# Attention's eight pairs of groups: from a loop with a start and a tail to one written-out order

**Profile.** How to read it: one execution, slowest core, us unless ns; L and a number is a source line. 1 busy time by engine, 2 the same in 40 slices (tenths; PEclk the granted TensorE clock), 3 DMA queues, 4 the chain that set the end, 5 groups by cost and what they waited for, 6 DMA issues and landing times. The chain is left out here.

```text
span 2913.7 us, 62120 instructions
## 1 busy us (share of the span) xinstructions
PE 2756.2 (95%) x19826; PEld 1275.8 (44%) x19826; DVE 2175.7 (75%) x4733; ACT 1472.4 (51%) x3234; POOL 1706.5 (59%) x696
## 2 busy tenths in 40 slices
PE   6999999949999999999999999999998799999998
PEld 4555555513444444444443444444443344444443
DVE  7787878668888787787887887877882676667874
ACT  3333333225666566666666666656666333333332
POOL 0333333326889787897887898878988222222222
PEclk9999999969999999999999999999999899999999
DMA  7444443250410221122022112201200333356554
GB/s 258 160 142 148 148 148 119 100 94 15 148 28 25 44 47 17 36 43 43 11 47 44 26 27 44 47 17 37 43 17 8 118 117 103 130 220 216 211 216 177
DMA packets 141473, 264.89 MB, mean 91 GB/s; under 512 B 16945, under 2 KB 58033, under 8 KB 139218
## 3 DMA queue, kind: packets, MB, share of 16 engines
q1 hardware_dynamic: 118098, 210.29, 26.2%
q10 hardware_dynamic: 23040, 50.34, 4.7%
HBM read 152.83 MB, written 107.48 MB: 89 GB/s over the span
## 5 line engine op out<-in xcount | busy, mean ns | idle before, releaser
L1395 ACT ACTIVATE probs<-bank 128x512 f32<-128x512 f32 (+6 forms) x2368 | 969.9, 493 | 474.9 <-PE bank L1554 466.6
L1363 POOL TENSOR_TENSOR added<-probs 128x2048 f32<-128x2048 f32 (+3 forms) x176 | 606.1, 3448 | 209.1 <-ACT probs L1395 193.1
L1445 DVE CUSTOM_DVE_ANT_0 bank<-bank,mask_wide 128x512 f32<-128x512 f32 (+3 forms) x1024 | 579.1, 615 | 186.0 <-PE bank L1528 180.2
L1554 PE MATMUL bank<-q_stack,k_stack 97*128 97x512 f16 (+6 forms) x2368 | 680.3, 327 | 20.7 <-issue 9.0
L1366 POOL TENSOR_TENSOR added<-added,probs 128x2048 f32<-128x2048 f32 (+2 forms) x208 | 664.1, 3193 | 34.5 <-ACT probs L1395 21.0
L1528 PE MATMUL bank<-k_stack,q_stack 96*128 96x512 f16 (+4 forms) x2560 | 634.1, 313 | 34.8 <-DMA v_slot<-v_parts 33.7
L1450 DVE TENSOR_REDUCE partial<-bank 128x1 f32<-128x512 f32 (+2 forms) x896 | 551.3, 662 | 142.4 <-PE bank L1528 141.9
L2118 PE MATMUL bank<-w_first,mats 128*128 128x512 f16 x2304 | 512.5, 381 | 22.9 <-DVE mats L1972 17.5
L1566 PE MATMUL bank<-probs,v_slot 128*32 128x512 f32 (+6 forms) x4736 | 485.8, 498 | 18.6 <-issue 18.2
L1833 POOL TENSOR_TENSOR result<-tile,shared 128x512 f32<-128x512 f32 x128 | 166.9, 1309 | 473.6 <-DVE tile L1983 235.9
L848 POOL TENSOR_TENSOR rotated<-by_cos,by_sin 128x512 f32<-128x512 f32 x80 | 138.4, 1730 | 414.5 <-DVE by_sin L1096 414.5
(11 more groups left out here) (157 smaller groups left out, 3120.6 us busy)
## 6 DMA issues: line engine op xcount, KB each, us to landing
q_stack<-q_parts SPq DMA_DIRECT2D x96, 256.0 KB, 8.9
xin<-x ACTq DMA_DIRECT2D x32, 512.0 KB, 7.1
ctx_parts<-scaled SPq DMA_DIRECT2D x64, 256.0 KB, 2.5
quarters<-ctx_parts SPq DMA_DIRECT2D x32, 512.0 KB, 4.1
dense_parts<-result ACTq DMA_DIRECT2D x64, 256.0 KB, 2.9
quarters<-xt_parts SPq DMA_DIRECT2D x32, 512.0 KB, 6.2
shared<-dense_parts SPq DMA_DIRECT2D x32, 512.0 KB, 4.8
shared<-x SPq DMA_DIRECT2D x32, 512.0 KB, 6.4
```

The costliest lines, as they stand in the source:

```text
L1363: nc.gpsimd.tensor_tensor(dst, of(members[0]), of(m), ALU.add).then_inc(units_added, 1)
L1395: nc.scalar.activation(probs[PROB_SLOT[unit % UNITS]][:, h, 0:columns], banks[at][:, 0:columns], ACT.Exp, scale=SM_SCALE).then_inc(prob_do ...
L1445: last = nc.vector.tensor_tensor_reduce(src[:, i, :], src[:, i, :], mask_wide[:, PSUM_BANK - w:PSUM_BANK], 1.0, LOWEST, ALU.add, ALU.max, ...
L1554: last = nc.tensor.matmul(o, a, b, start=(m == 0), stop=(m == len(mms) - 1), skip_group_check=True)
```

**Old kernel.**

- median of three runs: 2915.44 us (2914.59 to 2916.34)
- profiled execution: 2915.39 us, span 2913.7 us
- PE (TensorE matmul) busy: 2756.2 us, 95%
- DVE (VectorE) busy: 2175.7 us, 75%
- POOL (GpSimd) busy: 1706.5 us, 59%
- ACT (ScalarE) busy: 1472.4 us, 51%
- granted TensorE clock, mean: 0.974

**Computes.**

```python
def attention(xn):                     # B=2, S=2048, 8 key heads, 4 query heads each, head size 32
    qkv = einsum('bsh,oh->bso', xn, w_qkv) + b_qkv
    q, k, v = split(qkv)               # q: 32 heads; k, v: 8 heads, each shared by 4
    q, k = rope(q), rope(k)
    scores = einsum('bqhd,bkhd->bhqk', q, k) / 32
    # blocks of 64: causal, and (within 16 blocks or every eighth block)
    scores = where(mask, scores, finfo.min)
    probs = softmax(scores)
    ctx = einsum('bhqk,bkhd->bqhd', probs, v)
    return einsum('bsh,oh->bso', ctx, w_dense) + b_dense

xn = layernorm(x)
out = x + attention(xn) * silu(xn @ W.T + b + adapter(xn))
```

**Modification.** The loop, its start and its tail are gone: `Schedule.run` goes on until all eight pairs are placed, and each engine's program is written out from that one list. No position at which all streams must stand at a cut is left. The semaphore values are constants. Probability buffers and buffers of additions are taken in turn (`unit % PROBRING`, `g % ADDRING`) over all pairs. In the model of the policy, GpSimd's additions that find no free buffer now stay in a list and are placed in the order once the column sums that free one have been (`add_up`), and `sums` is an option only when its additions are placed. The functions of SyncE, GpSimd, ScalarE, VectorE and TensorE lose the register `r` in the same way; the diff shows some of them.

```diff
@@ -52,10 +52,9 @@
 KU = KC // 2
 PARTS = 7
 
-PASSES = GROUPS // 2 - 1
+PAIRS = GROUPS // 2
 BATCH, LEAD, ROW_DELAY = 1, 8000, 2
 SOON, MOST, SWITCH, FEW, LONE = 50.0, 99, 100.0, 200.0, 1500.0
-LAGS = (3, 2)
 
 
...
@@ -250,17 +249,15 @@
         self.reads, self.exps = [], []
         self.folded, self.placed, self.unit_done, self.add_done, self.slot_free = {}, {}, {}, {}, {}
         self.left, self.room = {}, {}
-        self.add_room = [0.0] * ADDRING
+        self.adding, self.begun, self.ended, self.add_room = [], 0, 0, 0.0
         self.context_free = self.sum_free = self.split_done = 0.0
         self.totals, self.contexts, self.ending = {}, {}, []
         self.ops = []
 
-    def positions(self):
-        return dict(bank=self.bank, row=self.row, score=self.score, value=self.value, sum=self.sum)
-
-    def options(self, limit):
+    def options(self):
+
         out = {}
-        if self.score < limit["score"]:
+        if self.score < PAIRS * QH * self.U:
             n, h = divmod(self.score, QH)
             s, c, i, _ = self.units[n % self.U]
             q = n // self.U * 2 * NCH + s * NCH + c
@@ -274,18 +271,18 @@
             held = self.exps[-SCORERING] if len(self.exps) >= SCORERING else 0.0
             if ok:
                 out["scores"] = max(ready, held) + AFTER_OTHERS
-        if self.bank < limit["bank"]:
+        if self.bank < PAIRS * self.N:
             held = self.reads[-MAXRING] if len(self.reads) >= MAXRING else 0.0
             out["bank"] = max(min(self.free), held) + AFTER_OTHERS
-        if self.row < min(self.fold, limit["row"]):
+        if self.row < self.fold:
             out["row"] = max(min(self.free), self.folded[self.row]) + AFTER_OTHERS
-        if self.value < min(self.score // QH, limit["value"]):
+        if self.value < self.score // QH:
             i = self.units[self.value % self.U][2]
             out["values"] = max(self.unit_done[self.value], self.context_free if i == 0 else 0.0) + AFTER_OTHERS
-        if self.sum < limit["sum"]:
+        if self.sum < PAIRS * self.G:
             s, c, i, group, _ = self.sums[self.sum % self.G]
             last = self.sum // self.G * self.U + self.first_unit[s * NCH + c] + group[0][-1]
-            if last < self.score // QH:
+            if last < self.score // QH and (not group[2] or self.sum in self.add_done):
                 ready = self.add_done[self.sum] if group[2] else self.unit_done[last]
                 out["sums"] = max(ready, self.sum_free if i == 0 else 0.0) + AFTER_OTHERS
         return out
@@ -319,8 +316,7 @@
         at = min(range(WIDE), key=lambda b: self.free[b])
         return at, self.user[at]
 
-    def step(self, limit):
-        options = self.options(limit)
+    def step(self, options):
         kind = self.choose(options)
         narrow = kind in ("row", "values", "sums")
...
@@ -358,13 +354,14 @@
             pair = self.sum // self.G
             self.pe += pe_time("sums", group)
             if group[2]:
-                self.add_room = self.add_room[1:] + [self.pe + AFTER_PE]
+                self.ended, self.add_room = self.ended + 1, self.pe + AFTER_PE
             for m in {d[0] for d in group[3]}:
                 n = pair * self.U + self.first_unit[s * NCH + c] + m
                 self.left[n] -= 1
                 self.room[n] = max(self.room[n], self.pe + AFTER_PE)
             self.ops.append(("sums", self.sum))
             self.sum += 1
+            self.add_up()
             if last:
                 q = pair * 2 * NCH + s * NCH + c
...
@@ -398,14 +395,27 @@
         for j, (m, _, width) in enumerate(adds):
             if m == i:
                 a = n // self.U * len(self.adds) + self.adds.index((self.added.index(g % self.G), j))
-                self.ops.append(("add", a))
-                self.pool = max(self.pool, self.exps[-1] + SETTLE, self.add_room[0] + SETTLE if j == 0 else 0.0)
-                self.pool += ADD_FIXED + ADD_COLUMN * width
+                users = [n - i + x for x in (members[:2] if j == 0 else (m,))]
+                self.adding.append((a, g, j == 0, j == len(adds) - 1, width, self.exps[-1], users))
+        self.add_up()
+
+    def add_up(self):
+
+        while self.adding:
+            a, g, first, last, width, ready, users = self.adding[0]
+            if first:
+                if self.begun - self.ended == ADDRING:
+                    return
+                self.begun += 1
+                self.pool = max(self.pool, self.add_room + SETTLE)
+            self.adding.pop(0)
+            self.ops.append(("add", a))
+            self.pool = max(self.pool, ready + SETTLE) + ADD_FIXED + ADD_COLUMN * width
+            if last:
                 self.add_done[g] = self.pool
-                for x in members[:2] if j == 0 else (m,):
-                    k = n - i + x
-                    self.left[k] -= 1
-                    self.room[k] = max(self.room[k], self.pool)
+            for k in users:
+                self.left[k] -= 1
+                self.room[k] = max(self.room[k], self.pool)
 
     def take_maxima(self):
         s, c, bank = self.banks[self.bank % self.N]
@@ -443,78 +453,14 @@
             if not now and kind == "invert":
                 return
 
-    def run(self, limit):
-
-        self.ops = []
-        while any(v < limit[k] for k, v in self.positions().items()):
-            self.step(limit)
+    def run(self):
+
+        options = self.options()
+        while options:
+            self.step(options)
+            options = self.options()
         self.end_chunks(now=True)
         return self.ops
-
-    def after(self, start, pairs):
-
-        sizes = dict(bank=self.N, row=2 * NCH, score=QH * self.U, value=self.U, sum=self.G)
-        return {k: v + pairs * sizes[k] for k, v in start.items()}
-
...
-def attention_order():
-
-
-
-
-
-    free = Schedule()
-    cut = dict(score=QH * free.first_unit[NCH], value=free.first_unit[NCH] - LAGS[0],
-               sum=len([1 for x in free.sums if x[0] == 0]) - LAGS[1], row=NCH, bank=0)
-    target = cut["score"] * sum(free.columns) / (QH * free.U) + free.ahead
-    columns = 0
-    while columns < target:
-        columns += free.columns[cut["bank"] % free.N]
-        cut["bank"] += 1
-    cut["row"] = sum(1 for p in range(2) for e in free.ends if e + p * free.N <= cut["bank"] - ROW_DELAY)
-    prologue = free.run(cut)
-    user = [list(u) for u in free.user]
-    for p in range(PASSES):
-        body = shifted(free.run(free.after(cut, p + 1)), free, p)
-    ended = [list(u) for u in free.user]
-    sizes = dict(bank=free.N, row=2 * NCH, scores=QH * free.U)
-
-    def earlier(users, pairs):
-        return [[(k, m - pairs * sizes[k]) for k, m in u] for u in users]
-
-
...
@@ -1181,35 +1127,15 @@
             for_all_steps(body)
 
 
-def ring_slots(n, size):
-
-
-    short = -n % size
-    rounds = (n + short) // size
-    slots = []
-    for i in range(rounds):
-        slots += range(size - ((i + 1) * short // rounds - i * short // rounds))
-    return slots
-
-
-def use_before(slots, i):
-
-    return max([j for j in range(i) if slots[j] == slots[i]]
-               + [j - len(slots) for j in range(i, len(slots)) if slots[j] == slots[i]])
-
-
 def attend(nc, ctx_parts, q_stack, k_stack, v_slot, qk_loaded, load_group, load_first_weights,
            ident32, ident_bf, mask_q, mask_k, mask_early, mask_late, banks):
 
 
-
-    ahead, one_pass, behind = attention_order()
     plan = Schedule()
+    order = plan.run()
     UNITS, BANKS, SUMS, ADDS, ROWS = plan.U, plan.N, plan.sums, plan.adds, 2 * NCH
     SCORES, NSUMS, NADDS = QH * UNITS, plan.G, len(plan.adds)
-    PAIRS = GROUPS // 2
-    PROB_SLOT = ring_slots(UNITS, PROBRING)
-    ADD_SLOT = ring_slots(len(plan.added), ADDRING)
+    NADDED = len(plan.added)
     with ExitStack() as ctx:
         def sb(name, shape, dt):
...
-            section(0, ahead, False)
-            load_first_weights(sp)
-            with sp.Fori(0, PASSES) as r:
-                section(r, one_pass, True)
-            section(PASSES, behind, False)
-            store(0, PAIRS * ROWS - 1)
+            for o in order:
+                if o[0] == "row":
+                    place_row(o[1])
+                    if o[1] == 0:
+                        load_group(sp, 1, 0)
+                    if o[1] == ROWS - 1:
+                        load_first_weights(sp)
+                elif o[0] == "split" and o[1]:
+                    store(o[1] - 1)
+                elif o[0] == "context" and o[1] % NCH == NCH - 1 and o[1] // ROWS + 1 < PAIRS:
+
+                    sp.wait_ge(values_done, first_unit(o[1] + 1))
+                    load_group(sp, o[1] % ROWS // NCH, o[1] // ROWS + 1)
+            store(PAIRS * ROWS - 1)
             for i in range(2):
                 sp.wait_ge(row_placed[i], PLACED * (PAIRS * ROWS // 2))
...
-            def add(r, a):
+            def add(a):
                 g, j = ADDS[a % NADDS]
```

(217 more changed lines are left out.)

61 lines of the change are left out of this document (19 added, 42 removed).

**After the run.** Change in run time: -1.4%.

The changed kernel takes 2874.05 us (median of four runs, 2870.37 to 2876.67) against 2915.02 us (2914.06 to 2916.34) before: the ratio is 0.9858 with a 95% interval of 0.9841 to 0.9875, 41 us less by the medians. The profiled execution took 2870.37 us, its span is 2868.6 us, 45.1 us shorter than the span before.

A forecast was written before the change was run, and what follows sets the result against it. TensorE, busy 97% of attention's looped stretch, sets the pace. Pauses of 27.2 us plus 20 us of clock make 47 us, or seven passes at 7.4 us make 52 us; taking off 50 us gives 2865 us, range 2850 to 2888 us.

The forecast's parts named there:

- the last steps of the sum: TensorE in attention: 47 us by pauses and clock, 52 us by passes, perhaps one or two more; 50 us taken off.
- the pauses are the loop's: TensorE in attention: ten pauses that no other engine ends, two to a pass, 27.2 us, are what the loop costs.
- the register arithmetic of the waits: TensorE's waits in the loop: counted as nothing, since the only pauses by issue before matmuls are the ten.
- a pause also costs clock: TensorE beside the pauses: granted clock drops, 3.4 us of full-speed time for each of six returns, 20 us.
- the second count behind the 50 us: TensorE's looped stretch: 67 fewer matmuls per 200 us than behind the loop, 7.4 us a pass, seven passes 52 us.
- The bonus that was added: Attention: full ring of eight probability buffers and one policy without cut points may give one or two us more.
- The strongest way to the other side: TensorE's instruction delivery: late code, eight times as long, three pauses per pair of groups, 106 us, 2974 us; slower overall 0.04.
- The milder form: TensorE in attention: the second pause of each pass and its clock stay, about 2890 us; no chance of its own given.
- The stretch behind the loop: TensorE's already written-out code: 1807 matmuls in 200 us at clock 1.00, so written-out code is delivered fast enough.

**Why the prediction was nearly right.**

The prediction was 2865 us with a range of 2850 to 2888 us; 2874.05 us was measured. The direction and the mechanism held, and the gain, 41 us where 50 were forecast, was mis-sized in the last steps of the sum.

**The main cause.** The gain comes from TensorE's loop alone: at each return to the loop's start TensorE stood idle until a packet of its program had been fetched, and again some 20 us later. With the loop written out on TensorE only, all else as before, the kernel took 2868.52 us; with it kept on TensorE only and written out on the four other engines, 2915.09 us, no gain. With the old order written out on all engines it took 2871.51 us: the new order and the fuller rings of buffers gave nothing that can be measured beside the 2874.05 us of the whole change.

**That the pauses are the loop's** was predicted from ten pauses of 27.2 us in all, before matmuls that no other engine held up. Right. All are gone, and a body of two passes, which has two returns instead of six, took 2884.67 us, so that a return costs (2914.83 - 2884.67) / 4 = 7.5 us. There were twelve and not ten: at the second place of two returns TensorE's wait, 3.9 us for both, was put down to VectorE, and it went with the loop as well. That the register arithmetic of the waits costs nothing, as predicted, is borne out: the body of two passes keeps 7644 of the 8990 instructions that the loop adds, but only 13.2 of its 43.3 us.

**What a return costs has two parts.** The first, a pause of 2.5 to 3.7 us at the return itself, stays when nothing is being loaded. The second, 2.2 us some 20 us later, needs the bulk load of the next group's q, k and v into SBUF, which starts just behind the return: with those loads left out it was gone at all six returns, and the looped kernel took 2889.81 us. Written out, the same kernel without loads took 2870.61 us. So of the six returns' cost, 2889.81 - 2870.61 = 19.2 us (3.2 us a return) is the loop by itself and 2915.34 - 2889.81 = 25.5 us (4.3 us a return) is the loop together with the load. The page of the profile has two queues that carry instructions; before:

```profile
q8 instruction: 184, 3.01, 0.4%
q14 instruction: 151, 1.24, 0.1%
```

and with only TensorE's loop written out (packets, MB, share of 16 engines):

```profile
q8 instruction: 157, 2.57, 0.4%
q14 instruction: 151, 1.24, 0.1%
```

Only q8 changed, so q8 carries TensorE's program, in packets of 3.01 MB / 184 = 16 KB. The body of the loop stands in the program once and was executed seven times, yet the loop fetched 27 packets more than seven bodies written out: a return makes TensorE fetch again code that it ran before. How many packets a return adds has to be worked out, since the looped program also executes more instructions, 62120 against 58465 on the two pages, all 3655 on TensorE, where only its loop differs. At 2.57 MB for 39652 matmuls and weight loads and a few others an instruction takes some 65 bytes, so about 14 of the 27 packets are these instructions and about 13 are left, two for each return (an estimate).

The trace shows such a packet at every one of the twelve pauses of the kernel before. At the six returns it starts within 0.12 us of the start of the pause, takes 1.1 to 1.7 us, and TensorE's next matmul starts 1.5 to 1.9 us after it has landed. At the six second places a packet starts 0.4 to 0.9 us before the pause, and the next matmul starts 1.3 to 1.5 us after it has landed, at the two pauses put down to VectorE as well. This second packet started 17.1 to 17.6 us behind the first matmul after the return, at the end of the group's load, and 6.0 to 8.7 us behind it when the loads were left out. So the second pause is a packet of TensorE's program that comes late behind the load. Why it comes too late there and not beside the written-out program is not shown: there two packets lay 18.4 us apart beside a load (1145.8 and 1164.1 us, with the old order written out), and TensorE did not stop.

The Trainium skill (Runtime: NRT & Kernel Launch, section "Instruction fetch mechanics") says that each engine's instruction memory is refilled in 16 KiB blocks over the sequencer's own DMA queue, in sequence, and that a taken branch to code outside of what is held forces a fetch before execution goes on. The trace agrees: packets of 16 KB, and a pause of about 3 us at every return. The same section says that crossing from one block to the next in sequence is mostly hidden. That agrees too: written out, TensorE has no pause by issue in attention.

**That a pause also costs clock** was priced at 3.4 us of full-speed time for each return, read at one return, 20 us in all. The trace before gives 18.8 us over the six returns, so the sum came out close, but the price is no constant of a pause. It comes in pieces of about 1.7 us, none, one or two for a return, and with the loads left out and the second pauses gone only 6.9 us were lost.

The Trainium skill (Advanced Engine Details and Errata, section "Control Flow Timing") gives a compare-and-branch about 108 ns. The pause at a return is 23 to 34 times that, 2.5 to 3.7 us in the traces, so the jump's own time says nothing about its price here.

**The step that failed** is the second count behind the 50 us: 7.4 us lost in a pass by the number of matmuls, times seven passes, gave 52 us. But a loop of seven passes has six returns, and no pause by issue shows where it is entered: 6 x 7.4 = 44 us, against the 45.1 us of the profiled executions. The 7.4 us itself, close to the 7.5 us a return that were measured, was in part luck. It came from comparing 1740 matmuls in a looped stretch of 200 us (1600 to 1800 us) with 1807 in a later one (2000 to 2200 us), and the two hold different work: the changed kernel has 1798 and 1838 in them. Like with like, 1798 - 1740 = 58 matmuls at 8.99 in a microsecond, it is 6.5 us.

**The bonus that was added** for the full ring of eight buffers and the order without cuts, one or two us, did not come. Instead, TensorE's waits for GpSimd's additions grew, over the whole of attention, from 14.6 to 20.1 us. That is no property of the new order, since the old order written out on all engines has 20.8 us of them. Nor does it come from a faster TensorE: with TensorE alone written out they stayed at 14.5 us, and with TensorE looped and the other four engines written out they were 20.2 us. So it is writing out the other engines that brings them; by which step is open, and so is what they cost. In the last of these runs they were 5.6 us longer and the time did not change (2915.09 against 2914.83 us); the kernel with TensorE alone written out is 3.0 us faster than the one with all engines written out, 2868.52 against 2871.51 us. Taken in full, 27.2 us of pauses, 18.8 us of clock and 3.9 us of waits for VectorE behind the returns make 49.9 us, less 5.5 us 44.4 us, against 45.1 us between the profiles. The medians are 41.0 us apart; the profiled execution of the changed kernel was its fastest.

**The strongest way to the other side**, that written-out code comes too late and brings three pauses per pair of groups (2974 us), fell: not one pause by issue is left before a matmul of attention. The milder form, in which the second pause stays (2890 us), fell too. The stretch behind the loop, which was written out already in the kernel before and ran at clock 1.00, rightly showed that written-out code comes fast enough.

**What to carry to other kernels.**

Where one engine sets the pace and is fed from a hardware loop, look for pauses by "issue" at the start of each pass and at a fixed distance behind it, and multiply by the returns, not by the passes. Here a return cost 7.5 us: 3.2 us by itself and the rest because a bulk load began right behind it. Here the loops on the engines with room cost nothing, so it was enough to write out the engine that is the bottleneck (2868.52 us, the lowest time of all), or to make the body longer, which takes away returns in proportion (4 of 6 returns less gave 30 us). And where a pause by "issue" stands, look at the engine's instruction queue in the same microseconds: here each pause had its packet.

Before a new order is credited with a gain, run the old order in the new form: here it had the whole gain.

**What the runs showed of the hardware.**

- A written-out program of TensorE was fetched in packets of 16 KB and never kept TensorE waiting in attention, at 1798 matmuls in 200 us and, in one stretch, with the DMA engines at a share of 1.01. The loop saved no fetching: 3.01 MB were fetched on TensorE's queue with it and 2.57 MB without.
- Late code can stop TensorE without a return just before. With two passes in the body it paused 1.8 us until 1068.45 us, some 80 us ahead of the next return, during a group's load. A packet of its program had started at 1065.7 us, 20.5 us after the one before it, and landed 1.4 us before TensorE went on, as at the other pauses. The time between packets alone does not decide it: with the old order written out two packets lay 20.8 us apart (the second at 969.8 us) and TensorE did not stop. This happened once; why there and not at the other loads is open.
- A pause of about 3 us lowers the clock only sometimes: behind the 3.67 us pause of one return it stayed at 1.00, and behind another of 3.09 us it was at 0.74 in the stretch of 10 us that holds the pause and at 0.91 in the next. What decides it is open.
